# Row sums of four heads at once in 32-column tiles, with the inverse spread by VectorE copies

**Profile.** The page is one execution under the profiler, slowest core; times in us unless marked ns, Lnnn a source line. Parts: engine busy times, 40 slices in busy tenths (PEclk is TensorE's granted clock), DMA queues, the critical chain, the costliest instruction groups (busy, mean ns, idle before and its releaser), DMA issues.

```text
span 1141.2 us, 17895 instructions
## 1 busy us (share of the span) xinstructions
PE 1083.3 (95%) x5456; PEld 716.6 (63%) x5456; DVE 833.5 (73%) x1249; ACT 557.7 (49%) x816; POOL 744.9 (65%) x405
## 2 busy tenths in 40 slices
PE   3889998799999999999999999999999999999997
PEld 3889996545656565656565656565656666566554
DVE  7999985678777776777677776777677777767642
ACT  4746543345454545444544454445444545454553
POOL 3466635367766776677667766676667666867765
PEclk8999998699999999999999999999999999999998
DMA  5533236654445544554455436543654274516400
GB/s 198 187 109 115 89 111 148 139 139 98 98 105 147 116 89 103 147 116 97 98 133 124 107 82 149 121 102 75 156 120 111 56 175 104 126 44 145 101 2 19
DMA packets 86427, 128.37 MB, mean 112 GB/s; under 512 B 27498, under 2 KB 45420, under 8 KB 85872
## 3 DMA queue, kind: packets, MB, share of 16 engines
q1 hardware_dynamic: 86240, 126.81, 45.7%
q10 hardware_dynamic: 144, 1.05, 0.3%
HBM read 22.43 MB, written 16.78 MB: 34 GB/s over the span
## 4 chain that ended last, share of the span: by engine, by line
PE 76%; DVE 4%; issue 2%; DMA 1%; POOL 1%; ACT 0%; SPq 0%; DVEq 0%; POOLq 0%
PE a_bank_o L1346 20%; PE a_bank_s L1332 12%; PE a_bank_m L1307 10%; PE a_bank_s L1333 10%; PE a_bank_f L1270 8%; PE a_bank_f L89 7%; PE a_bank_d L1357 5%; PE a_bank_f L1258 2%; DVE kept_work L1117 1%; DVE a_mx L1140 1%; DVE kept_work L1132 1%; DMA a_q<-kept_qs 1%; POOL a_psum L956 0%; PE a_bank_m L1280 0%; PE a_bank_s L1280 0%
## 5 line engine op out<-in xcount | busy, mean ns | idle before, releaser
L1140 DVE TENSOR_REDUCE a_mx<-a_bank_m 128x2 f32<-128x1024 f32 x251 | 306.3, 1220 | 222.2 <-PE a_bank_m L1307 222.2
L1062 ACT ACTIVATE a_p<-a_bank_s 128x1024 f32<-128x1024 f32 x256 | 262.5, 1025 | 352.0 <-PE a_bank_s L1333 351.3
L956 POOL TENSOR_TENSOR a_psum<-a_psum,a_p 128x1024 f32<-128x1024 f32 x128 | 308.5, 2410 | 28.4 <-ACT a_p L1062 22.7
L952 POOL TENSOR_TENSOR a_psum<-a_p 128x1024 f32<-128x1024 f32 x64 | 157.2, 2456 | 243.3 <-PE a_bank_d L1357 129.9
L1346 PE MATMUL a_bank_o<-a_p,a_v 128*64 128x512 f32 x1024 | 250.7, 605 | 0.1
L1332 PE MATMUL a_bank_s<-a_q,a_k 68*128 68x512 f32 x512 | 219.2, 428 | 2.6 <-DVE a_mx L1140 1.4
L1333 PE MATMUL a_bank_s<-a_q,a_k 128*128 128x512 f32 x512 | 204.2, 399 | 0.0
L1332 PEld LDWEIGHTS a_bank_s<-a_q,a_k 68*128 68x128 f32 x512 | 97.4, 190 | 134.5 <-issue 85.4
L1307 PE MATMUL a_bank_m<-a_k,a_q 66*128 66x512 f32 x502 | 166.4, 413 | 16.0 <-DVE a_mx L1140 14.7
L1346 PEld LDWEIGHTS a_bank_o<-a_p,a_v 128*64 128x64 f32 x1024 | 63.4, 136 | 120.0 <-issue 116.9
L1307 PEld LDWEIGHTS a_bank_m<-a_k,a_q 66*128 66x128 f32 x502 | 91.0, 193 | 48.3 <-DVE a_mx L1140 25.9
(11 more groups left out here) (194 smaller groups left out, 1658.9 us busy)
## 6 DMA issues: line engine op xcount, KB each, us to landing
a_q<-kept_qs SPq DMA_DIRECT2D x128, 256.0 KB, 4.4
kept_work<-kept_qs SPq DMA_DIRECT2D x128, 128.0 KB, 2.3
a_q<-kept_qs SPq DMA_DIRECT2D x128, 128.0 KB, 2.3
a_k<-kept_work SPq DMA_DIRECT2D x96, 128.0 KB, 4.0
kept_xT<-scratch_xt SPq DMA_DIRECT2D x8, 1024.0 KB, 5.1
kept_qs<-in_x SPq DMA_DIRECT2D x8, 512.0 KB, 4.1
scratch_xt<-xTh SPq DMA_DIRECT2D x8, 512.0 KB, 4.5
scratch_xt<-xTl SPq DMA_DIRECT2D x8, 512.0 KB, 5.2
```

Source lines behind the costliest of these rows:

```text
L952: pool.tensor_tensor(psum[:], p[:, 0], p[:, 1], ALU.add).then_inc(psum_done, 1)
L956: pool.tensor_tensor(psum[:], psum[:], p[:, kt], ALU.add).then_inc(psum_done, 1)
L1062: act.activation(p[:, kt], bank_s[:], ACT.Exp).then_inc(exp_done, 1)
L1140: dve.tensor_reduce(mx[:, parity, 2 * i:2 * i + 2], bank[:], axis=AX.X, op=ALU.max).then_inc(max_done, 1)
```

**Old kernel.**

| what | before |
|---|---|
| time, median of 3 (range) | 1142.69 us (1142.44 to 1144.25) |
| profiled execution, time and span | 1142.94 us, 1141.2 us |
| busy share PE, DVE, ACT, POOL | 95%, 73%, 49%, 65% |
| 250 to 1110 us: PE busy | 848.33 of 860.00 us |
| 250 to 1110 us: PE waits for the reductions (L1140) | 11.7 us in 8 waits |
| L1357 row sums, L1346 weighted values: PE busy | 68.4 us, 250.7 us |
| L1155, L1157, L1163 (Newton pair, normalize), median of one | 690, 699, 692 ns |
| L1117 addition of two SBUF tiles, shortest, median, longest | 676, 682, 2849 ns |
| L956, L952 GpSimd's sums, mean of one | 2410, 2456 ns |

**Reference program.**

```python
x = L0_attn_x                                   # (8, 512, 256)
xn = _layernorm(x, axis=-1)
# inside the attention
attn = jax.nn.softmax(attn, axis=-1)
out = jnp.einsum('bhqk,bhkd->bhqd', attn, v)
out = out.transpose(0, 2, 1, 3).reshape(b, l, H * HD)
return out @ Wo
x = x + _L0_attn_ref(xn, ...) + _L0_ffn_ref(xn, ...)
```

**Modification.** The sums of all four heads of a step are now taken at once, into four quarters of `bank_d` of 32 rows each (`ones` has 32 columns), after both pairs are done; `psum` holds four heads. Inversion and Newton step run once a step. `spread` then copies the inverse, so that each head's stands in 64 rows: one copy of 128 partitions and four of 32. The normalizing product reads the inverse from SBUF instead of `bank_d`, in place in `o`. `mx` keeps its maxima in columns 96 to 111, so that `negate` reads rows 96 to 127; `sum_keys` of the second half moves from unit 2 to unit 4.

```diff
-        def row_sums(r, transposed):
-
-            pe.wait_ge(psum_done, 3 * (r + 1))
-            if past(r, 1):
-                pe.wait_ge(o_done, r)
-            if transposed is not None:
-                pe.wait_ge(neg_lo, transposed + 1)
-            for j in range(2):
-                last = pe.matmul(bank_d[j * HD:(j + 1) * HD], ones[:], psum[:, j], start=True, stop=True)
+        def row_sums(s, transposed):
+
+            pe.wait_ge(psum_done, 6 * (s + 1))
+            if past(s, 1):
+                pe.wait_ge(newton_done, s)
+            if transposed:
+                pe.wait_ge(neg_lo, s + 2)
+            for h in range(G):
+                last = pe.matmul(bank_d[TILE[h]:TILE[h] + 32], ones[:], psum[:, h], start=True, stop=True)
             last.then_inc(den_mm, 1)
...
-        def normalize(r, half):
-
-            dve.wait_ge(rden_done, r + 1)
-            dve.tensor_tensor(bank_d[:], bank_d[:], rden[:], ALU.mult).then_inc(first_done, 1)
-            dve.wait_ge(first_done, r + 1)
-            dve.scalar_tensor_tensor(out=bank_d[:], in0=bank_d[:], scalar=-2.0, in1=rden[:], op0=ALU.add,
+        def newton(s):
+
+            dve.wait_ge(rden_done, s + 1)
+            dve.tensor_tensor(bank_d[:], bank_d[:], rden, ALU.mult).then_inc(first_done, 1)
+            dve.wait_ge(first_done, s + 1)
+            dve.scalar_tensor_tensor(out=rden, in0=bank_d[:], scalar=-2.0, in1=rden, op0=ALU.add,
                                      op1=ALU.mult).then_inc(newton_done, 1)
...
+        def spread(s):
+
+            dve.wait_ge(newton_done, s + 1)
+            dve.tensor_copy(inverse[:, 1], inverse[:, 0]).then_inc(spread_done, 1)
+            dve.wait_ge(spread_done, 5 * s + 1)
+            for half, own in enumerate((0, 32)):
+                for at in (0, HD):
+                    dve.tensor_copy(inverse[at + 32 - own:at + 64 - own, half],
+                                    inverse[at + own:at + own + 32, half]).then_inc(spread_done, 1)
+
+        def normalize(s, g):
+
+            dve.wait_ge(spread_done, 5 * (s + 1))
+            for half in range(2):
+                raw = o[:, raw_slot(g, half)]
+                dve.wait_ge(raw_done, 2 * s + half + 1)
+                dve.scalar_tensor_tensor(out=raw, in0=inverse[:, half], scalar=-1.0, in1=raw, op0=ALU.mult,
+                                         op1=ALU.mult).then_inc(o_done, 1)
...
+                    if u == 2 and (past(b, 1) or g > 0):
+                        newton(s - 1)
+                        spread(s - 1)
                     if u == 3 and (past(b, 1) or g > 0):
-                        normalize(2 * s - 1, 1)
+                        normalize(s - 1, g - 1)
...
-                    if u == 7:
-                        normalize(2 * s, 0)
...
-                    if u == odd_sums(g) and g % 2 == 0 and (past(b, 1) or g > 0):
-                        row_sums(2 * s - 1, None)
-                    if u == even_sums(g) and g % 2 == 1:
-                        row_sums(2 * s, s + 1 if nxt or g < KV - 1 else None)
+                    if u == sums_unit(g) and g % 2 == 0 and (past(b, 1) or g > 0):
+                        row_sums(s - 1, True)
```

More of the change, by code:

```diff
@@ L693, in phase_two @@
     AHEAD = 5
+    MAX_ROW = 96
     Wqh, Wql, Wkh, Wkl, Wvh, Wvl = kept.Wqh, kept.Wql, kept.Wkh, kept.Wkl, kept.Wvh, kept.Wvl
     Woh, Wol = sb("Woh", [P, PAIRS, D], F32R), sb("Wol", [P, PAIRS, D], F32R)
-    cos, sin, ident, ones = kept.cos, kept.sin, kept.ident, sb("ones", [P, HD])
+    cos, sin, ident, ones = kept.cos, kept.sin, kept.ident, sb("ones", [P, 32])
     xT, xt_in, acc = kept.xT, kept.xt_in, kept.acc
@@ L704, in phase_two @@
     mx = sb("mx", [P, 2, P])
-    nmh, nml = sb("nmh", [P, P], F32R), sb("nml", [P, P], F32R)
+    nmh, nml = k1[MAX_ROW:P, 0, 0:P], k1[MAX_ROW:P, 1, 0:P]
     p = sb("p", [P, TT, 2, L])
-    psum = sb("psum", [P, 2, L])
-    outs = sb("outs", [P, 4, L])
-    rden, o_raw, o = outs[:, 0], outs[:, 1], outs[:, 2:4]
+    psum = sb("psum", [P, G, L])
+    inverse, o = psum[:, 2:4], sb("o", [P, 3, L])
+    rden = inverse[:, 0]
+    TILE = (0, 64, 32, 96)
     oh, ol = sb("oh", [P, OT, L], F32R), sb("ol", [P, OT, L], F32R)
@@ L739, in phase_two @@
     ln_done, rden_done, first_done, newton_done = sem("ln_done"), sem("rden_done"), sem("first_done"), sem("newton_done")
+    spread_done = sem("spread_done")
     o_done, oh_done, ol_done = sem("o_done"), sem("oh_done"), sem("ol_done")
@@ L777, in holds_values, with sums_unit, raw_slot @@
         return not is_last(b) or (g, u) in ((0, 2), (0, 3), (0, 6), (0, 7), (1, 1), (2, 6), (2, 7), (3, 1))
-    def odd_sums(g):
+    def sums_unit(g):
         return 1 if g % 2 == 0 else 0
-    def even_sums(g):
-        return 5 if g % 2 == 0 else 6
-    stage = outs[:].rearrange("p n l -> p (n l)")
+    def raw_slot(g, half):
+        return 2 if half else g % 2
+    stage = psum[:].rearrange("p n l -> p (n l)")
     block = ctx.enter_context(nc.Block())
@@ L939, in lo_keys, with output_lo @@
                                ALU.subtract).then_inc(k_lo, 1)
-        def output_lo(r, half, slot):
+        def output_lo(r, raw, slot):
             pool.wait_ge(oh_done, r + 1)
-            pool.tensor_tensor(ol[:, slot], o[:, half], oh[:, slot].bitcast(F32), ALU.subtract).then_inc(ol_done, 1)
+            pool.tensor_tensor(ol[:, slot], o[:, raw], oh[:, slot].bitcast(F32), ALU.subtract).then_inc(ol_done, 1)
         def add_weights(s, u):
             n, kt, r = UNITS * s + u, u % TT, 2 * s + u // TT
+            sums = psum[:, 0:2] if u < TT else psum[:, 2:4]
             if kt == 1:
                 pool.wait_ge(exp_done, n + 1)
-                if past(r, 1):
-                    pool.wait_ge(den_mm, r)
-                pool.tensor_tensor(psum[:], p[:, 0], p[:, 1], ALU.add).then_inc(psum_done, 1)
+                if isinstance(s, int) and s == 0 and u == 1:
+                    pool.wait_ge(w_lo, 1)
+                if past(s, 1):
+                    if u < TT:
+                        pool.wait_ge(den_mm, s)
+                    else:
+                        pool.wait_ge(o_done, 2 * s)
+                pool.tensor_tensor(sums, p[:, 0], p[:, 1], ALU.add).then_inc(psum_done, 1)
             elif kt > 1:
@@ L955, in add_weights @@
                 pool.wait_ge(psum_done, 3 * r + kt - 1)
-                pool.tensor_tensor(psum[:], psum[:], p[:, kt], ALU.add).then_inc(psum_done, 1)
+                pool.tensor_tensor(sums, sums, p[:, kt], ALU.add).then_inc(psum_done, 1)
         pool.wait_ge(w_hi, 1)
@@ L967, in body @@
                     if u == 5 and (past(b, 1) or g > 0):
-                        output_lo(2 * s - 1, 1, (2 * g - 1) % OT)
+                        output_lo(2 * s - 2, raw_slot(g - 1, 0), (2 * g - 2) % OT)
                     add_weights(s, u)
+                    if u == 5 and (past(b, 1) or g > 0):
+                        output_lo(2 * s - 1, raw_slot(g - 1, 1), (2 * g - 1) % OT)
                     if u == 2 and rotates(b, g):
                         lo_queries(s + 2, g % 2, 0)
-                    if u == 3 and (past(b, 1) or g > 0):
-                        output_lo(2 * s - 2, 0, (2 * g - 2) % OT)
                     if u == 3 and g == 2 and not is_last(b):
@@ L981, in _ @@
         batches(pool, body)
-        output_lo(2 * STEPS - 2, 0, OT - 2)
-        output_lo(2 * STEPS - 1, 1, OT - 1)
+        output_lo(2 * STEPS - 2, raw_slot(KV - 1, 0), OT - 2)
+        output_lo(2 * STEPS - 1, raw_slot(KV - 1, 1), OT - 1)
     @block.scalar
@@ L1011, in values, with output_raw, invert, output_hi @@
                            ACT.Copy).then_inc(v_done, 1)
-        def output_raw(r):
+        def output_raw(s, g, half):
+            r, back = 2 * s + half, 2 if half else 4
             act.wait_ge(pv_mm, TT * (r + 1))
[L1016 to L1031, removed]
+            if past(r, back):
+                act.wait_ge(ol_done, r - back + 1)
+            act.activation(o[:, raw_slot(g, half)], bank_o[:], ACT.Copy).then_inc(raw_done, 1)
+        def invert(s):
+            act.wait_ge(den_mm, s + 1)
+            act.activation(rden, bank_d[:], ACT.Ln).then_inc(ln_done, 1)
+            act.wait_ge(ln_done, s + 1)
+            act.activation(rden, rden, ACT.Exp, scale=-1.0).then_inc(rden_done, 1)
+        def output_hi(r, raw, slot, b, g):
             act.wait_ge(o_done, r + 1)
@@ L1036, in output_hi @@
                 act.wait_ge(wo_mm, 2 * TT * b)
-            act.activation(oh[:, slot], o[:, half], ACT.Copy).then_inc(oh_done, 1)
+            act.activation(oh[:, slot], o[:, raw], ACT.Copy).then_inc(oh_done, 1)
         act.wait_ge(kept.keyrows_in, 16)
@@ L1063, in body @@
                     if u == 0 and (past(b, 1) or g > 0):
-                        output_raw(2 * s - 1)
+                        output_raw(s - 1, g - 1, 1)
+                    if u == 1 and (past(b, 1) or g > 0):
+                        invert(s - 1)
                     if u == 1 and g == 2 and not is_last(b):
@@ L1068, in body @@
```

(47 more changed lines are left out.)

**Predicted.** TensorE was taken to set the pace. Row sums -29, even-group stalls +48, odd-group stalls +11, existing stalls -11.7, tail +3 give +21 us: 1164 us, 8 times in 10 between 1126 and 1200.

**Effect.** Slower: a run takes 20.8% more time than it did.

The kernel after takes 1380.34 us (median of 4 runs, 1379.07 to 1383.81), the kernel before 1142.95 us in the same comparison: a ratio of 1.2076, 95% interval 1.2055 to 1.2097. It is slower by 237 us, eleven times the forecast change of 21 us, and far outside the range of 1126 to 1200 us.

What follows compares the result with a forecast made beforehand.

Steps and rivals of the forecast that it cites:

- the price of the spread: TensorE's waits for VectorE's max reduction: 48 us in even groups, 11 in odd ones, less 11.7 already there.
- The room in the unit: VectorE between two max reductions: 4.31 us of additions less TensorE's 1.66 us wait leave about 2.65 us free.
- The copy's own time: VectorE, copy of 512 elements: about 0.3 us, estimated from a cast of 2,048 in 1.21 us.
- The stalls: TensorE before the max reduction: some 3 us in each of 16 even groups, 0.7 in the odd ones.
- The saved row sums: TensorE: one row-sum pass of 0.91 us goes in each of 32 groups, 29 us in all.
- The products with both inputs in SBUF: VectorE's two normalizing products: now also read only SBUF while GpSimd works; no separate size given.
- The tail: End of the kernel: grows by the copies and a second product, about 3 us.

**Why the prediction missed: right place, wrong sizes, and a clock left out.**

The main cause of the 237 us is the spread's copies. Without the five copies the kernel takes 1171.5 us instead of 1380.3, and five such copies put alone into the kernel before bring that to 1379.6 us. They delay VectorE's next max reduction, TensorE stands before the one bank of maxima, and its clock drops. The step of the prediction that failed is the price of the spread: 59 us of stalls, and nothing for the clock after them. The runs showed 134.7 us of stalls and about 111 us for the clock.

- **The room in the unit: right.** The prediction took it that about 2.65 us of VectorE work fit between two reductions before TensorE stops. From the start of the Newton pair to the next reduction the kernel after has 660.69 - 652.46 = 8.23 us and TensorE waits 5.62 us: 2.61 us were free. With 5.65 us of work (Newton pair and six copies from PSUM) it waits 3.04 us: again 2.61. In the third group of a batch, from the query addition on, it is 733.17 - 723.01 = 10.16 us and a wait of 7.53: 2.63.

- **The copy's own time: too short.** 0.3 us was estimated, 1.5 us for five; alone a copy takes 0.41 to 0.43 us, and five take 2.2 us.

- **The stalls: mis-sized.** Two waits for GpSimd, about 3 us, were expected in each spread. Here GpSimd took its turn between copy and copy: in the first group of a batch the five copies took 6.75 us beside four GpSimd instructions in a row, so about 4.5 us of waiting (over all spreads but the last the copies took 4.5 to 6.75 us, 6.1 in the mean). In the third group the query addition of 2.69 us stands in the same unit and used up the 2.65 us of room, which the forecast had left to the pair and the copies. The stalls became 5.6 and 7.5 us in the first and third group of a batch (3 was forecast) and 2.0 and 2.9 in the others (0.7), together 134.7 us instead of 59. Copies from PSUM, which kept to 0.68 to 0.70 us beside the same GpSimd work, made the kernel 86 us faster although there was one more of them. With three such copies, which need about the VectorE time of the five alone, it took 1222.7 us: some 158 us hang on these waits, and some 51 us on the copies' own time, for which the forecast had left almost nothing beside the waits. The Trainium skill, page "SBUF — State Buffer", section "Who interferes with whom", says that a VectorE instruction in a two-port mode, which a copy can enter, and a GpSimd instruction lock each other out for a whole instruction, and that one with at most one SBUF input outside those modes does not contend. The trace agrees: a copy started at 653.91 us ended 0.29 us after the GpSimd addition that had been running, and the copies with a PSUM input all kept to 0.68 to 0.70 us.

- **The clock: left out.** The sum counted stalls as lost time and no more. But the granted clock fell from 1.00 to 0.50 (2.4 to 1.2 GHz) during the stall of 5.62 us and came back only about 4 us after TensorE had work again. TensorE's busy time rose by 82 us while the row sums gave back 29 us, so about 111 us come from the lower clock (weighing each busy stretch by its granted clock gives 102); with the copies alone in the kernel before, where no matmul was saved or added, it was 82 us. Of the 216 us by which the kernel missed the forecast of 1164, it is the largest part; the stalls beyond the forecast are 76 us, and the waits of the output matmuls 25. The Trainium skill, page "TensorE: Matmul & The Clock Gate", section "What's actually happening", names the same two levels, 1.2 GHz and 2.4 GHz; the trace shows both.

- **The saved row sums: right in size, with some luck.** 29 us were forecast from two passes of 0.91 us becoming one of 0.91. Four tiles of 32 columns took 1.00 us together, but half of the passes before had taken about 0.96 us: 29 us.

- **The products with both inputs in SBUF: only where GpSimd runs.** Waits were expected. In the kernel after the products took 0.69 us, since GpSimd was idle at that moment: its next instruction, the split of the outputs, needs these very products and waited 3.54 us. Without the copies they met its earlier work and took 1.84 us.

- **Missed beside it:** the output matmuls now wait 25.3 us for GpSimd's split of the outputs, and did not before. With neither copies nor waiting products the kernel still took 1163.8 us, 20 us above the kernel before, with 25.0 us of these waits and with TensorE busy for as long as before (1082.7 us), since a lower clock used up what the row sums saved. So the change did not win even with its spread left out. The tail, from the last row sums to the end, grew from 13.9 us (1127.3 to 1141.2) to 18.9 us (1359.2 to 1378.1), where 3 us more were forecast.

In sum: TensorE gained 155 us of idle time, 123 of it before the reduction (134.7 - 11.7) and 25 before the output matmuls; the lower clock adds about 111 us; the row sums take 29 us off. That is 237 us. The clock's share is what is left of this sum, and so an estimate.

**What to carry to other kernels.**

Before VectorE gets a row of copies within SBUF, look at what GpSimd does at that moment: take each copy as one GpSimd instruction long while GpSimd has work queued, not as long as the copy alone, or leave the source in PSUM. Read the room from a stall that is already in the trace (work between two instructions less the wait that it caused); here it held to 0.05 us. Then list all that stands in that unit in each group: an addition that stays there uses the same room. Where TensorE sets the pace, a stall of several us had a second price here, the clock after it, and that belongs in the sum.

**What was not expected of the hardware.**

- Back-to-back copies of VectorE don't keep GpSimd out: with work queued on both sides they took turns, and five copies took up to 6.75 us instead of 2.2 us.
- A copy of 512 floats per row takes 0.42 us within SBUF and 0.69 us from PSUM, but beside GpSimd the slower kind is the faster: 1.13 us in the mean (144.0 us for 128 copies) against 0.69 us.
- TensorE's clock went to 0.50 in a wait of 5.62 us. The length of a wait alone does not tell: before the change the waits of 1.66 us left the clock at 1.00 (514 to 520 us), and with neither copies nor waiting products it was at 0.50 from 400 to 402 us, after a wait of 1.31 us. Across the kernel after, 31 waits for the reduction with 134.7 us in all went with a mean granted clock of 0.89, against 0.978 before.
- Copies of 32 partitions to another quarter take as long as a copy of 128 partitions in place: 0.69 us each from PSUM.
